# Linear attention: the norms' root behind the fourth query and key projection, and a silu behind it

### What does this kernel compute?

```python
qkvu = x @ W_qkvu.T
q, k, v, u = jnp.split(qkvu, 4, axis=-1)
q, k = _silu(to_heads(q)), _silu(to_heads(k))      # 16 heads of 16
...   # o: scores with decay inside a block, a carried state kv between blocks
o = o * jax.lax.rsqrt(jnp.mean(o * o, axis=-1, keepdims=True) + EPS)
x = _layernorm(x + (u * o) @ W_out.T)              # (x - mean) / sqrt(var + 1e-5)
```

### Which lines change?

The first four pieces of a segment, not the first three, are now projections, so the piece with the layer norm and the root comes behind the fourth query and key block, and the outputs and the projections behind it keep taking turns. Behind the root ScalarE takes a silu of one column into a spare place that nothing reads.

```diff
@@ linear_steps
-        pieces = proj[:3] or [[], [], []]
-        proj = proj[3:]
+        pieces = proj[:4] or [[], [], [], []]
+        proj = proj[4:]
         for k in range(5):
             pieces += outs[k:k + 1] + proj[k:k + 1]
         pieces += proj[5:]
@@
-        act_spare = sb("act_spare", [P, 3], F32)
+        act_spare = sb("act_spare", [P, 3 + SEGS], F32)
@@ linear_act, kind == "root"
                     e.activation(L.root[:, s % 2, :], L.msq[:, :].rearrange("p (n t) -> p n t", t=HP)[:, :, 0], ACT.Sqrt,
                                  bias=attn_eps[:, :], scale=1.0 / D).then_inc(signals["rms_root"], 1)
+                    e.activation(act_spare[:, 3 + s:4 + s], ln_eps[:, :], ACT.Silu)
```

### What does the profiler show before the change?

How to read it: one execution, slowest core, us unless ns; L and a number is a source line. 1 busy time by engine, 2 the same in 40 slices (tenths; PEclk the granted TensorE clock), 3 DMA queues, 4 the chain that set the end, 5 groups by cost and what they waited for, 6 DMA issues and landing times.

```text
span 1264.6 us, 21967 instructions
## 1 busy us (share of the span) xinstructions
PE 1178.1 (93%) x8248; PEld 553.1 (44%) x8248; DVE 710.6 (56%) x1421; ACT 909.7 (72%) x1318; POOL 428.8 (34%) x408
## 2 busy tenths in 40 slices
PE   7889999998998999999899999999999999989997
PEld 4445555555465666666311122222222222346665
DVE  3457778778688988788531222332222322376776
ACT  6244433341877776333499999999999999888894
POOL 4545555562443444455450000001000000055552
PEclk9989999999899999999899999999999999999999
DMA  7878798782100000132211011011011110000011
GB/s 217 171 147 197 161 188 174 156 182 40 50 1 1 1 1 2 37 117 100 69 26 43 26 35 34 26 34 34 26 34 37 34 34 8 1 1 18 34 35 50
DMA packets 51527, 81.61 MB, mean 65 GB/s; under 512 B 6988, under 2 KB 36428, under 8 KB 48332
## 3 DMA queue, kind: packets, MB, share of 16 engines
q1 hardware_dynamic: 51416, 80.15, 26.4%
HBM read 54.96 MB, written 25.17 MB: 63 GB/s over the span
## 4 chain that ended last, share of the span: by engine, by line
PE 46%; ACT 22%; issue 16%; DVE 7%; POOL 4%; DMA 3%; SPq 1%; ACTq 0%; DVEq 0%; POOLq 0%
ACT prob L1790 17%; PE psum L974 8%; PE psum L1465 4%; PE psum L1289 4%; PE psum L1258 4%; PE psum L994 4%; PE psum L1771 3%; PE psum L1760 2%; PE psum L1468 2%; PE psum L1732 2%; DMA parts_dram<-parts 2%; PE psum L552 2%; DVE x L399 1%; PE psum L558 1%; DVE scored L736 1%
## 5 line engine op out<-in xcount | busy, mean ns | idle before, releaser
L1790 ACT ACTIVATE prob<-psum 128x1024 f32<-128x1024 f32 x512 | 472.5, 1232 | 6.4 <-PE psum L1760 3.5
L1771 PE MATMUL psum<-prob,v_all 128*32 128x512 f32 x2048 | 274.2, 607 | 0.0
L1760 PE MATMUL psum<-q_stack,k_stack 51*128 51x512 f16 x1024 | 187.8, 389 | 25.3 <-issue 3.1
L1760 PEld LDWEIGHTS psum<-q_stack,k_stack 51*128 51x128 f16 x1024 | 45.1, 93 | 296.0 <-ACT prob L1790 279.1
L1806 DVE STREAM_TRANSPOSE turned<-psum 128x512 f32<-128x512 f32 x32 | 23.0, 717 | 236.9 <-PE psum L1771 236.9
L974 PE MATMUL psum<-xT,w_first 128*128 128x512 f16 x512 | 124.2, 389 | 8.4 <-ACT gate L1015 5.4
L1184 POOL TENSOR_TENSOR total<-total,square_h 128x512 f32<-128x512 f32 x56 | 82.3, 1469 | 112.8 <-ACT square_h L1035 110.6
L552 PE MATMUL psum<-xT,w_qkvu 128*128 128x512 f32 x192 | 95.3, 627 | 9.6 <-DMA w_qkvu<-in_w_qkvu 8.3
L477 POOL TENSOR_TENSOR tq_diff<-tq_mag,tq_raw 128x512 f32<-128x512 bf16 x8 | 9.3, 1164 | 279.5 <-DVE tq_mag L464 279.5
L1389 POOL TENSOR_TENSOR hidden<-gate 128x512 f32<-128x512 f32 x64 | 73.7, 1151 | 79.4 <-ACT gate L1310 73.2
L736 DVE TENSOR_TENSOR scored<-psum,decay 128x512 f32<-128x512 f32 x128 | 85.4, 682 | 24.0 <-PE psum L582 23.8
(11 more groups left out here) (183 smaller groups left out, 2000.0 us busy)
## 6 DMA issues: line engine op xcount, KB each, us to landing
parts_dram<-parts SPq DMA_DIRECT2D x96, 128.0 KB
parts_dram<-parts SPq DMA_DIRECT2D x32, 256.0 KB, 2.8
q_stack<-parts_dram SPq DMA_DIRECT2D x16, 384.0 KB, 6.1
k_stack<-parts_dram SPq DMA_DIRECT2D x16, 384.0 KB, 7.2
q_stack<-parts_dram SPq DMA_DIRECT2D x96, 64.0 KB, 2.1
k_stack<-parts_dram SPq DMA_DIRECT2D x96, 64.0 KB, 2.1
xT<-in_xT SPq DMA_DIRECT2D x8, 512.0 KB, 10.9
x<-in_x SPq DMA_DIRECT2D x4, 1024.0 KB, 13.8
```

Of the source, the lines that this page charges most:

```text
L1760: m = e.matmul(pairs[r][:, h * N:(h + 1) * N], A.k_stack[head_rows(h), s, pair, kb * P:(kb + 1) * P], A.q_stack[head_rows(h), s, pair, th ...
L1771: m = e.matmul(out_bank(n)[j * HP:(j + 1) * HP, :], v_all[:, b * TB + kb, unit * HU + j, :], A.prob[:, n % 3 * 2 + j // 2, j % 2 * N:(j % ...
L1790: e.activation(A.prob[:, buf, :], pairs[k % 3][:, :], ACT.Exp, scale=SCORE_SCALE).then_inc(signals["a_exp"], 1)
```

### How fast was the old version?

| | |
|---|---|
| median of three runs | 1266.23 us (1266.03 to 1268.11) |
| the profiled execution, its own time | 1266.71 us |
| its span | 1264.6 us |
| TensorE / ScalarE / VectorE / GpSimd busy, whole span | 93% / 72% / 56% / 34% |
| 188 to 224 us, one segment (36.00 us): TensorE / VectorE / ScalarE / GpSimd busy | 34.18 / 28.97 / 13.92 / 20.25 us |
| the four matmuls of one query or key block (L552) | 1.94 us |
| ScalarE: silu of a block / copy to its first part / second part | 0.60 / 0.64 / 0.61 to 0.63 us |
| VectorE: one decay product (L736) | 0.68 us |

### Did it help?

New time over old: 1.010, so slower.

The changed kernel takes 1278.92 us (1277.46 to 1281.51) against 1266.13 us before, measured beside it: 12.8 us slower, ratio 1.010 with a 95% interval of 1.0081 to 1.0120. The profiled execution of the changed kernel took 1279.03 us.

The account below looks back on a forecast made before the run. TensorE was taken as nearly full (34.18 of 36.00 us busy). Per segment 2.4 us of new waits less 1.3 gave about 1 us net, 6 us over six, plus 0.3 at the end; 1271 us predicted, range 1259 to 1279.

Parts of the forecast that it names:

- Direction and place: Linear attention, segments 1 to 6: the later root makes almost always busy VectorE late and TensorE wait; slower given 0.55.
- The delay: Square root's load starts near 192.7 instead of 189.69 us; VectorE stands some 3 us, not 0.66, and is about 2.5 late.
- gets back the 1.3 us: TensorE, each of six segments: later outputs remove the quantization sum's wait for VectorE's add, 1.3 us against 2.4 lost.
- The strongest way to the other side: Later outputs remove the add's wait and VectorE catches up in idle time: six times 1.3 us less, 1259 us; faster 0.27.
- The silu: ScalarE's 1.28 us silu load moves behind the root; last key projection's silu starts about 2 us earlier, off the path.
- The end: Segment 7 loads the square root's table once more, 1.28 us, mostly in idle time: 0.3 us.

### Why was the prediction right in its mechanism and too small in its size?

**Direction and place: right.** The prediction said that the root, put behind the fourth projection, makes VectorE late where it has no slack, and that TensorE pays. With the root alone moved, and the outputs and value projections in their old turns, the kernel took 1279.86 us, against 1278.92 for the whole change and 1266.13 before. With only the outputs moved it took 1266.96 us. So the piece with the layer norm and the root, put behind the fourth projection, is the main cause of the 12.8 us.

**The delay: right, term by term.** The square root's table load was to start 3 us later: it starts 3.25 us later in its segment. VectorE was to stand some 3 us instead of 0.66: it stands 1.11 us for the matmuls of attention scores behind the fourth projection and 2.10 us for the root, 3.21 us. It was to be 2.5 us late: its reciprocal is 3.25 us late, the quantization behind the normalization 1.80 us (the normalization took 1.38 instead of 2.22 us, and one decay product, 0.60 us from start to start, is done ahead of it now), and VectorE's magnitudes of the segment's second chunk of weights, which the quantization sum on TensorE reads, 2.1 us.

**The step that failed: "gets back the 1.3 us".** The prediction estimated 2.4 us of new waits of TensorE in a segment, set against them 1.3 us, the old wait of the quantization sum for VectorE's add of an output, and came to 1 us net in each of six segments, with 0.3 us at the end. That sum gives 1272.5 us; 1271 was stated, and no step accounts for the difference. The 1.3 us was too much from the start: it was the longest of three waits that took 2.6 us together, and in all six segments that wait took 4.4 us. None of it came back. The add's wait did go. But the same matmul reads VectorE's magnitudes, which were now late, and in the six segments it stood 4.4 us for them. Even with magnitudes on time nothing comes back: with only the outputs moved, the magnitudes started 14.80 us into segment 2 (14.83 before), the add's wait was gone too, and the kernel still took 1266.96 us, as in that segment this matmul and two behind it stood 0.32, 0.24 and 0.46 us for results of VectorE.

In segments 2 and 3 the loss was 2.02 and 2.18 us, the full lateness at the magnitudes (2.10 and 2.12 us); over the six segments it was 11.87 us, twice the 6 us of the sum. The result lies 0.08 us inside the stated range, and two of its four runs lie above the range's end of 1279 us: that the range held was luck.

**Why VectorE can't catch up in its idle time.** The strongest way to the other side was that it would. VectorE stood 0.97 us ahead of those magnitudes before and 0.95 us after, so there was idle time, but no slack: it waits there for ScalarE's copy of the next weights, which waits for GpSimd's last product of the chunk before, which waits for VectorE. The idle time moves along with the delay. In segment 2 of eight traces the time from those magnitudes to the next segment's first sum is 21.97 to 22.05 us, but for one in which the clock fell, while the magnitudes start between 14.01 and 16.95 us into the segment.

**The silu: right.** It was to cost nothing by itself and to give nothing that is on the path. The silu added alone to the old order took 1266.14 us, ratio 0.9999 (0.9987 to 1.0010); the new order without it took 1281.03 us, which the noise doesn't set apart from the whole change. The projection's silu did start 2.2 us earlier in its segment, and the projection's second part was no earlier (0.2 us later).

**The end: the size came out, the cause was not shown.** The additional load of the square root's table in segment 7 was put at 0.3 us. From the segment's first mean square to its second the loss was 0.40 us, but this load starts at 320.19 us, 0.12 us ahead of the second, so it didn't make that loss. From 317.3 to 320.3 us TensorE's granted clock was 0.52, where the kernel before still had 1.00. From the second mean square to the end of the span both kernels take 956.8 us, so in sum the load cost nothing.

**Not foreseen: the clock.** Segment 4 lost 3.20 us, 1.18 us more than segment 2. There TensorE's granted clock fell to its lower level (1.2 of 2.4 GHz) for most of 4 us. Timeline windows of the changed kernel (the column behind POOL is the granted clock):

```profile
210.00:214.00 4.00, 2.73 (x22) 1.92 (x23) 3.02 (x7) 1.39 (x3) 3.56 (x3) 1.00 1.02 181
214.00:218.00 4.00, 3.54 (x21) 2.17 (x19) 3.66 (x8) 0.38 (x1) 0.00 (x0) 0.62 0.87 204
```

Ahead of the fall TensorE stood 1.03, 0.24 and 0.46 us within 4 us. In segments 2 and 3 the same three waits left the clock at 1.00, so the waits alone don't settle when it falls. The trace of before shows no such stretch between 76 and 312 us; the one with only the root moved shows two.

**How the delay adds up.** By VectorE's rows in segment 4, the 2.09 us at the magnitudes are 1.11 us of standing for the scores and 1.44 us more for the root (2.10 against 0.66), less 0.84 us of a shorter normalization (1.38 against 2.22), plus 0.31 us of a longer running maximum in the quantization (1.00 against 0.69): 2.02 us. With both roots replaced by a silu, so that no table is loaded, VectorE still stood 1.11 and 0.68 us in segment 2 with the root late, and not at all with the root in its old place; the normalization took 3.08 against 2.69 us. That makes 2.18 of 2.35 us. So the standing is the larger part with the table load and without it.

**Left open.** Without the table loads the changed kernel took 1274.42 us and the old order 1262.12. So of the distance of about 12 to 13 us the load itself explains at most a small part. The parts above are read from single segments; no run changed the wait for the scores, the normalization's meeting with GpSimd, or its place ahead of the quantization one at a time.

### What carries over to other kernels?

A piece that several engines share isn't moved on one engine: putting ScalarE's root behind a projection also put VectorE's normalization behind a matmul of TensorE and ahead of other work. Before counting idle time as slack, follow what ends it. Here the chain goes back to the delayed engine itself (VectorE, GpSimd, ScalarE, VectorE), and 2.1 us of delay made segments 2 and 3 2.0 and 2.2 us longer. And when a change removes a wait, look for the next operand of the same instruction, and for what the instructions behind it wait for.

### What did the runs show of the hardware?

The four normalizations of VectorE (128x256 float32 each, scalars per partition) took 1.38 us together where GpSimd stood still (the changed kernel; 0.41 us each, overlapping), and 3.08 us where GpSimd ran its subtractions of two tiles at the same time (the changed kernel without table loads); single ones then took from 0.40 to 1.25 us. So 1.42 us won from the wait for the root were met by 1.70 us lost here. The Trainium skill, SBUF — State Buffer, section "Who interferes with whom", says that VectorE in a two-port mode and GpSimd share a pair of ports as an exclusive lock, and that the one that comes second blocks until the first is done; the longest of these times, 0.85 us over the shortest beside subtractions of 1.15 us, agrees with that. In which mode these normalizations ran, no row shows.

The quantization's running maximum, one column, shows the same more plainly. In segment 2 of the changed kernel it started 0.16 us behind a subtraction of GpSimd, took 1.00 us and ended with it (126.08 and 126.07 us); without table loads, where GpSimd stood still, it took 0.16 us. VectorE and GpSimd, changed kernel:

```profile
125.08 1.00 DVE L455 TENSOR_TENSOR peak<-peak,tq_top 128x1 f32<-128x1 f32 x1
124.92 1.15 POOL L799 TENSOR_TENSOR parts<-rest,parts 128x512 bf16<-128x512 f32 x1 [2.09 <-ACT parts L663]
```
